# Attention over sorted edges: where tile offsets, last-node factors and the weighting are handled

**Trace summary.** The page is one execution under the profiler, slowest core; times in us unless marked ns, Lnnn a source line. Parts: engine busy times, 40 slices in busy tenths (PEclk is TensorE's granted clock), DMA queues, the critical chain, the costliest instruction groups (busy, mean ns, idle before and its releaser), DMA issues. The chain is left out here.

```text
span 3381.0 us, 43725 instructions
## 1 busy us (share of the span) xinstructions
PE 2374.7 (70%) x12844; PEld 1871.0 (55%) x12844; DVE 1917.2 (57%) x3796; ACT 1152.3 (34%) x2927; POOL 1702.5 (50%) x1586
## 2 busy tenths in 40 slices
PE   1786777777765078866999867777776879999000
PEld 1554555656544045545777655555554779999000
DVE  7755888888875022234332278888888641111436
ACT  0323555454533033321222244545554023333002
POOL 1046777777734511115720177777773007777322
PEclk9998999999986589988999989999999979999555
DMA  5326877777703221123333487777773022222213
GB/s 176 100 82 204 239 240 229 233 232 231 221 6 100 97 92 50 49 83 118 148 128 149 165 243 236 233 221 230 221 230 104 30 39 67 50 59 46 69 41 131
DMA packets 218126, 475.30 MB, mean 141 GB/s; under 512 B 54325, under 2 KB 102884, under 8 KB 213948
## 3 DMA queue, kind: packets, MB, share of 16 engines
q0 software_dynamic: 95776, 256.51, 26.3%
q1 hardware_dynamic: 122140, 216.27, 19.1%
HBM read 368.67 MB, written 103.95 MB: 140 GB/s over the span
## 5 line engine op out<-in xcount | busy, mean ns | idle before, releaser
L853 POOL DMA_INDIRECT kv<-kvr_d,step_rel x440 | 495.9, 1127 | 357.3 <-POOLq L85 211.7
L949 PE MATMUL pm<-kv,pick 128*128 128x264 f32 (+1 forms) x1760 | 519.1, 446 | 181.2 <-issue 173.7
L853 POOL DMA_INDIRECT kv<-kv_d,step_src x440 | 497.6, 1131 | 154.6 <-issue 124.7
L949 PEld LDWEIGHTS pm<-kv,pick 128*128 128x128 f32 x1760 | 364.4, 217 | 273.6 <-issue 209.4
L936 PE MATMUL pq<-acc,hot 128*128 x1760 | 442.8, 397 | 56.8 <-ACT hot L884 52.5
L936 PEld LDWEIGHTS pq<-acc,hot 128*128 128x128 f32 x1760 | 348.6, 201 | 134.9 <-issue 81.0
L610 POOL DMA_INDIRECT sort_d<-gpair,gplace x256 | 254.0, 992 | 288.0 <-POOLq L85 167.0
L2272 POOL DMA_INDIRECT rs<-gs_d,pair x256 | 260.6, 1018 | 84.1 <-issue 84.1
L1000 DVE TENSOR_TENSOR prod<-pq,kv 128x1024 f32<-128x1024 f32 x220 | 268.7, 1221 | 53.3 <-DMA kv<-kv_d,step_src 20.7
L1029 DVE SCALAR_TENSOR_TENSOR acc<-acc,keep,pm 128x264 f32 (+1 forms) x440 | 211.4, 481 | 125.1 <-PE pm L949 120.0
L891 ACT ACTIVATE gap<-iota,step_neg 128x128 f32<-128x128 f32 x880 | 278.6, 391 | 0.0
(11 more groups left out here) (427 smaller groups left out, 3875.8 us busy)
## 6 DMA issues: line engine op xcount, KB each, us to landing
loc<-loc_d SPq DMA_DIRECT2D x220, 256.0 KB, 4.5
kvr_d<-stage SPq DMA_DIRECT2D x25, 2048.0 KB, 6.4
y_d<-y SPq DMA_DIRECT2D x100, 128.0 KB
ybuf<-y_d SPq DMA_DIRECT2D x5, 2560.0 KB, 12.5
tab<-tab_d SPq DMA_DIRECT2D x336, 32.2 KB
row<-low_d SPq DMA_DIRECT2D x32, 256.0 KB, 3.2
w<-in_W SPq DMA_DIRECT2D x2, 4096.0 KB
xs_d<-bare POOLq DMA_DIRECT2D x1, 7482.0 KB, 34.7
```

The lines of the kernel that those rows point to most:

```text
L853: g.indirect_dma_start(kv[:, s % (RG * Q), 0:2 * D], None, kv_d, bass.IndirectOffsetOnAxis(idx_all[:, s:s + 1], 0), bounds_check=k_rows - ...
L949: ins = pe.matmul(pm[n % 3][:, 0:W], pick[:, m % 2, 2 * i + r, :], kv[:, s, D:D + W], start=(r == 0), stop=(r == 1))
```

**Old kernel.**

| What | Before |
|---|---|
| median of three runs | 3376.22 us |
| profiled execution, time / span | 3382.68 / 3381.0 us |
| busy: PE, DVE, ACT, POOL | 70%, 57%, 34%, 50% |
| 500 to 900 us: busy PE, DVE, ACT, POOL | 300.2, 353.9, 212.0, 309.4 us |
| 400 to 800 us: DVE waits ahead of line 1029 for line 949 | 34.7 us, 34 times |
| 400 to 800 us: busy in lines 1059, 1062, 1083, 1090 | 4.5, 2.5, 2.5, 2.5 us |
| gathers, issue to landing, median | 4.3 us |

**Task.**

```python
score = jnp.einsum('ehd,ehd->eh', q[dst], k[src]) * SCALE
mx = jax.ops.segment_max(score, dst, num_segments=n)
ex = jnp.exp(score - mx[dst])
denom = jax.ops.segment_sum(ex, dst, num_segments=n)
msg = (ex / denom[dst])[:, :, None] * v[src]
h_new = jax.ops.segment_sum(msg, dst, num_segments=n)
```

**Patch.** Tile numbers are stored as column offsets (tile times 264) and each engine loads a round's eight into one of two sets of registers; VectorE loads them a slot ahead of the round's first addition, behind the weighting. The weighting moves ahead of a group's second addition. The last-node one-hot row and the diagonal are made by ScalarE, the difference of maxima is folded into the exponential's bias, and the "plus one" of the factor is two more small products on TensorE, so that VectorE scales straight from PSUM. The turn of the shifted scores moves ahead of the next group's query picks. The score scale goes into the query weights and bias, and the gathers' bound is written to a register once.

```diff
@@ setup @@
-                done(e.tensor_copy(k.step_block[:, :], pair[0:1, :]))
+                done(e.tensor_scalar(k.step_block[:, :], pair[0:1, :], float(D + H), None, ALU.mult))
...
+                e.wait_ge(s_wqkv, 16)
+                done(e.tensor_scalar(wqkv[:, :, 0:D], wqkv[:, :, 0:D], QSCALE, None, ALU.mult))
@@ project0 @@
+                        e.tensor_scalar(b[:, 0:D], b[:, 0:D], QSCALE, None, ALU.mult).then_inc(s_bq, 1)
+                        e.wait_ge(s_bq, 1)
@@ edge_attention @@
...
-        nregs = [0]
+        flat = acc[:, :, :].rearrange("p t w -> p (t w)")
 
         def nodes(eng, regs, n):
 
-            nc.reg_load(regs, k.step_block[0:1, 8 * n:8 * n + 8])
-            return [eng.snap(r, min_val=0, max_val=NT - 1) for r in regs]
+            nc.reg_load(regs[n % 2], k.step_block[0:1, 8 * n:8 * n + 8])
+            return [eng.snap(r, min_val=0, max_val=(NT - 1) * (D + H)) for r in regs[n % 2]]
 
         def regs_of(eng, name):
             k.nsem += 1
-            return [eng.alloc_register(f"{name}{k.nsem}_{j}") for j in range(8)]
+            return [[eng.alloc_register(f"{name}{k.nsem}_{i}_{j}") for j in range(8)] for i in range(2)]
 
         with k.block() as block:
 
             @block.gpsimd
             def _(g):
+                k.nsem += 1
+                last_row = g.alloc_register(f"last_row{k.nsem}")
+                g.reg_mov(last_row, k_rows - 1)
                 for n in range(NG):
                     if n >= RG:
                         g.wait_ge(s_mm, 2 * (n - RG) + 2)
@@ -852,7 +866,7 @@
                         s = n * Q + r
                         g.indirect_dma_start(kv[:, s % (RG * Q), 0:2 * D], None, kv_d,
                                              bass.IndirectOffsetOnAxis(idx_all[:, s:s + 1], 0),
-                                             bounds_check=k_rows - 1, oob_is_err=True).then_inc(s_g[n % RG], 16)
+                                             bounds_check=last_row, oob_is_err=True).then_inc(s_g[n % RG], 16)
 
             @block.sync
             def _(sp):
@@ -904,12 +918,24 @@
                     if n + 1 < NG:
                         hot_gap(n + 1)
                     if t:
-                        a.wait_ge(s_fall, t)
-                        a.activation(shrink[0:heads, :], fall[0:heads, :], ACT.Exp, scale=scale).then_inc(s_shr, 1)
+                        if t >= 2:
+                            a.wait_ge(s_f, t - 1)
+                        a.activation(lastgap[0:heads, :], k.iota[0:heads, :], ACT.Abs, bias=k.lastloc[0:heads, t - 1:t],
+                                     scale=-1.0).then_inc(s_lgap, 1)
+                        a.wait_ge(s_met, t)
+                        a.activation(shrink[0:heads, :], met[0:heads, :], ACT.Exp, scale=-1.0,
+                                     bias=chain[0:heads, (t - 1) % 2, 2 * CS - 1:2 * CS]).then_inc(s_shr, 1)
                     if 0 <= m < NG:
                         pick_gap(m)
                     if n + 1 < NG:
                         hot_one(n + 1)
+                    if t:
+                        a.wait_ge(s_lgap, t)
+                        a.activation(lasthot[0:heads, :], lastgap[0:heads, :], ACT.Relu, scale=-1.0, bias=k.one[0:heads, 0:1]
+                                     ).then_inc(s_last, 1)
+                        a.wait_ge(s_shr, t)
+                        a.activation(diag[0:heads, 0:heads], k.ident[0:heads, 0:heads], ACT.Copy, scale=shrink[0:heads, 0:1]
+                                     ).then_inc(s_diag, 1)
                     if 0 <= m < NG:
                         pick_one(m)
                     if t is not None:
@@ -918,13 +944,14 @@
                             s = (t * CS + half * 8) % (RG * Q)
                             ins = a.activation(kv[:, s:s + 8, 2 * D:2 * D + heads],
                                                pd[:, 0:R].rearrange("p (h s) -> p s h", s=CS)[:, half * 8:half * 8 + 8, :],
-                                               ACT.Exp, scale=scale)
+                                               ACT.Exp)
                         ins.then_inc(s_ex, 1)
 
             @block.tensor
             def _(pe):
                 regs = regs_of(pe, "node")
                 node = [None]
+                pe.wait_ge(s_const, 3)
 
                 def query(n):
                     if n % 4 == 0:
@@ -934,7 +961,7 @@
                         pe.wait_ge(s_prod, n - 1)
                     for r in range(Q):
                         ins = pe.matmul(pq[n % 2][:, r * D:(r + 1) * D], hot[:, n % 2, r * P:(r + 1) * P],
-                                        tile_of(acc[:, 1:, 0:D], node[0][n % 4 * 2 + r // 2]), start=True, stop=True)
+                                        flat[:, W0:][:, bass.ds(node[0][n % 4 * 2 + r // 2], D)], start=True, stop=True)
                     ins.then_inc(s_q, 1)
 
                 def messages(m):
@@ -959,9 +986,15 @@
                     if n % 4 == 2 and n >= 10:
                         pe.wait_ge(s_ex, t)
                         pe.wait_ge(s_diag, t - 1)
-                        pe.matmul(pf, lasthot[0:heads, :], diag[0:heads, 0:heads], start=True, stop=True).then_inc(s_f, 1)
+                        pe.wait_ge(s_last, t - 1)
+                        pe.matmul(pf, ones8[0:heads, :], unit[0:heads, 0:heads], start=True, stop=False)
+                        pe.matmul(pf, lasthot[0:heads, :], lessid[0:heads, 0:heads], start=False, stop=False)
+                        pe.matmul(pf, lasthot[0:heads, :], diag[0:heads, 0:heads], start=False, stop=True).then_inc(s_f, 1)
                     if 0 <= n - 6:
                         messages(n - 6)
+                    if n % 4 == 1 and n >= 5:
+                        pe.wait_ge(s_dif, t)
+                        pe.transpose(pd[:, 0:R], dif[0:R, :], k.ident[0:R, 0:R]).then_inc(s_dt, 1)
                     if n + 1 < NG:
                         query(n + 1)
                     if n % 4 == 3 and n >= 3 and t < NC:
@@ -970,7 +1003,7 @@
                         if t:
                             pe.wait_ge(s_ex, t)
                         if t >= 2:
-                            pe.wait_ge(s_fac, t - 1)
+                            pe.wait_ge(s_res, 2 * t - 2)
                         pe.matmul(pt[0:R, :], cs[:, t % 2, :], k.ident[:, :], start=True, stop=False)
                         pe.matmul(pt[0:R, :], k.ident[0:R, 0:R], tab[0:R, t % 2, 3 * P + 4:TW], start=False, stop=True
                                   ).then_inc(s_t, 1)
@@ -978,17 +1011,17 @@
                         pe.wait_ge(s_ends, t)
                         pe.matmul(p8, k.rowhead[0:R, 0:heads], ends[0:R, :, :].rearrange("p s f -> p (s f)"), start=True,
                                   stop=True).then_inc(s_p8, 1)
-                    if n % 4 == 1 and n >= 5:
-                        pe.wait_ge(s_dif, t)
-                        pe.transpose(pd[:, 0:R], dif[0:R, :], k.ident[0:R, 0:R]).then_inc(s_dt, 1)
 
             @block.vector
             def _(e):
                 regs = regs_of(e, "sum_node")
-                node = [None]
+                node = [None, None]
                 e.memset(none[:, :], -BIG).then_inc(s_first, 1)
                 e.memset(acc[:, 0, :], 0.0).then_inc(s_first, 1)
                 e.memset(acc[:, 1:, D:], 0.0).then_inc(s_first, 1)
+                e.memset(ones8[:, :], 1.0).then_inc(s_const, 1)
+                e.memset(unit[0:heads, 0:heads], 1.0 / heads).then_inc(s_const, 1)
+                e.tensor_scalar(lessid[:, :], k.ident[0:H, 0:H], -1.0, None, ALU.mult).then_inc(s_const, 1)
                 e.wait_ge(s_first, 3)
 
                 def multiply(n):
@@ -1019,10 +1052,8 @@
                                     ALU.mult).then_inc(s_vm, 1)
 
                 def add(m, i):
-                    if m % 4 == 0 and i == 0:
-                        node[0] = nodes(e, regs, m // 4)
                     n = 2 * m + i
-                    to = tile_of(acc, node[0][m % 4 * 2 + i])[:, 0:W]
+                    to = flat[:, bass.ds(node[m // 4 % 2][m % 4 * 2 + i], W)]
                     e.wait_ge(s_mm, n + 1)
                     if n:
                         e.wait_ge(s_add, n)
@@ -1054,12 +1085,10 @@
                     e.wait_ge(s_scan, 4 * t + 4)
                     e.sem_inc(s_chain, 1)
                     if t:
+                        if t >= 2:
+                            e.wait_ge(s_shr, t - 1)
                         e.scalar_tensor_tensor(met[0:heads, :], chain[0:heads, b, 0:1], k.link[0:heads, n:n + 1], held,
-                                               ALU.add, ALU.max).then_inc(s_first, 1)
-                        e.tensor_scalar(lasthot[0:heads, :], k.iota[0:heads, :], k.lastloc[0:heads, t - 1:t], None,
-                                        ALU.is_equal).then_inc(s_first, 1)
-                        e.wait_ge(s_first, 3 + 2 * t)
-                        e.tensor_tensor(fall[0:heads, :], held, met[0:heads, :], ALU.subtract).then_inc(s_fall, 1)
```

(51 more changed lines are left out.)

**Estimate beforehand.** VectorE barely sets the pace; after the change GpSimd's gathers bind. GpSimd's waits (35.1 us), last products (20) and tails (2 to 3 per layer), less setup (1 to 2), give about 59 us off 3376: 3317 us, range 3285 to 3348.

**Outcome.** Change in run time: -2.7%.

The kernel takes 3287.13 us after the change (median of four runs, 3274.91 to 3303.24), beside 3379.66 us before: the ratio is 0.9728, with a 95% interval of [0.9683, 0.9773], 92.5 us less. The profiled execution's span fell from 3381.0 to 3285.1 us, 95.9 us.

A forecast was written before the change was run, and what follows sets the result against it.

The forecast's parts named there:

- The direction and the limit: Attention layers: VectorE gets far more time than it can use, then GpSimd, at about 96% of its pace, binds; faster 0.88.
- The last-node work: VectorE in the attention layers: the last-node operations that leave it were 12.0 us per 400 us.
- The register load: VectorE, ahead of a round's first addition: costs 1.09 us idle per round and would hide under the weighting.
- I expect these holds to stay: GpSimd gathers meeting VectorE's weighting: still held until it ends (1.48 us, against 1.01 us plus 0.30 us).
- The term for GpSimd's waits: GpSimd waiting for TensorE to free rows: all 35.1 us over both layers vanish.
- the last product's lag behind the last gather: End of each layer: 15.6 us, against about 5.5 us needed plus landing; about 10 us per layer, 20 in all, saved.
- The tail: The last six groups of each layer on VectorE: 2 to 3 us per layer saved.
- Setup's cost: Scaling in setup: takes 1 to 2 us back.
- A register write less on GpSimd: GpSimd's bounds register write ahead of gathers: dropping it gives nothing, since the 0.30 us is issue.
- the weighting's order: Weighting ahead of the second addition: TensorE starts earlier, so most of 34.7 us waiting in additions per 400 us goes.

**Why the prediction held, and where its sum was off.**

**The direction and the limit were right.** The prediction said that VectorE sets the pace only just, that the change frees far more VectorE time than can be used, and that GpSimd's gathers then bind. That is the main cause of the outcome. Before, VectorE freed the ring of gathered rows so late that GpSimd waited 15.2 us in 400 us; after, it waits 1.2 us and issues 289 gathers instead of 271. The two attention layers give 88.3 of the profiled 95.9 us: about 22 us less idle time between gathers, 35 us of shorter gathers, 20 us of shorter lag of the last product behind the last gather, and 11 us of shorter tail behind that product. That gathers bind after the change was shown twice: with three gathers per group instead of four the kernel fell from 3287 to 3221 us, and with the same four gathers no longer held by the weighting to 3226 us. That VectorE bound before was shown from two sides. With its register load alone issued early (and the stored offsets that this needs), 65 us came off. With the weighting alone moved ahead, the gathers took 35 us less, but GpSimd's waits for the ring rose from 35 to 100 us and the time stayed at 3383 us. And since another engine binds now, the parts do not add up: with the load put back late, and all else changed, the kernel took 3279 us, no more than with the whole change. The last-node work moved to ScalarE had no run of its own.

**The register load was read rightly.** The profile puts the 1.09 us ahead of the first addition down to the pair sums. The prediction took it for the load of eight registers, hidden if it is issued under the weighting. In the trace of before those sums were ready 0.6 us before VectorE came free (median of 56 rounds, by the trace's modelled ends), so in most rounds they were not what it waited for. With the load alone moved, 65 us went; put back in the changed kernel, the gap came back at 1.06 us. That 65 is close to the load's own 59 us (1.09 us x 27 rounds x 2 layers) is partly luck: VectorE's waits for pair sums fell by 91.5 us in that run, and what ended the gain was the gathers' pace, with gathers that had themselves become 48 us shorter.

**The step that failed is "I expect these holds to stay".** A gather that GpSimd issues while the weighting runs is held: it ends only after it. The prediction booked nothing for these holds, since the weighting stays. Each gather's mean fell from 1.13 to 1.09 us, 34.9 us over 880 gathers, and the gathers now set the pace, so that came off the time. The miss is 33.5 us (92.5 measured, 59 forecast); this term is as large, and the smaller errors below about cancel. The weighting's new place is not needed for it: with the weighting put back in the changed kernel the mean stayed at 1.09 us, and with only the load moved it fell to between 1.07 and 1.08 us. But with only the weighting moved it fell to 1.09 us as well, where VectorE set the pace and it gave no time. A hold depends on where in the weighting a gather happens to be issued; why each of these edits shortens the holds, and which pattern gives the fewest, was not tested and stays open.

**The term for GpSimd's waits was too large.** Its 35.1 us were booked as if all could vanish. They count 52 gathers' idle time, and every gather shows 0.30 us ahead of it also when nothing is waited for: 15.6 of the 35.1 us could not go. All idle time between the gathers of a layer, whatever ended it, fell by 21.7 us over both layers, from 289.3 to 267.6 us.

**The end of the layers was in part sized well.** 10 us per layer were forecast for the last product's lag behind the last gather; it was 11.3 and 8.8 us. The tail, from last product to last addition, was forecast to lose 2 to 3 us per layer and lost 6.2 and 5.1 us. The weighting's place ahead of the second addition is worth that much here: with that order undone in the changed kernel the tail was 6 to 7 us per layer longer. Setup's cost of 1 to 2 us showed as the first gather 1.9 us later. 9.5 us of the profiled difference lie outside the layers, 6.4 of them between the two, a stretch that varied by 10.6 us over the eight profiled executions; no part of it is tied to the change.

**A register write less on GpSimd gave nothing, as forecast:** the idle time ahead of a gather is 0.30 us with it and without it.

**What the forecast left out: the weighting's order is worth nothing by itself.** Moved ahead alone it took as long as before (3383 us, ratio 1.0008): the wait for pair sums fell from 34.7 to 18.6 us in 400 us, and a wait of 25.9 us for the exponentials took its place. In the whole change the scores are turned ahead of the query picks, and that wait is 6.0 us; that the turn's place makes this difference is argued from the timeline and was not run by itself. The forecast had no term for this condition.

**What to carry to other kernels.**

Ask of a fast engine's relief how far the next engine is from binding: here GpSimd ran at 96% of its pace before the change, so the early register load alone gave 65 of the 92 us, putting it back in the changed kernel cost nothing clear of its scatter, and the next step is not on the engine that was relieved. An idle time's named releaser is only the last semaphore: where its producer ended long before, look for a register load or another instruction that isn't shown, and try moving it. An operation moved earlier needs its inputs moved earlier too, and a mean duration above the median (1.13 against 1.01 us for a gather here) is a term of the sum that another engine's schedule can change.

**What was not expected of the hardware.**

An indirect gather issued on GpSimd while VectorE does the weighting, a multiplication with both sources in SBUF, is held until that ends and 0.88 to 0.90 us more: up to 2.1 us, against 1.01 us. Of the 177 gathers that began in a weighting of the kernel before, more than 0.2 us ahead of its end, 176 were held; of the 300 that began so in the product, the reduction or the addition, none of which multiplies or adds two tiles that both lie in SBUF, none was. With one of the weighting's two sources in PSUM, and the same 1.21 us of VectorE, none of 158 was held. The Trainium skill, page "SBUF — State Buffer", section "Who interferes with whom", says that a VectorE instruction with two SBUF inputs contends with a GpSimd instruction that reads SBUF, and that one with at most one such input does not, outside the two-port performance modes. The trace agrees, if issuing a gather counts as reading SBUF, at 1.09 us for a mean gather in the first form and 1.01 us in the second.

A load of eight registers costs VectorE 1.06 to 1.09 us where it stands right behind a wait for VectorE's own last operation, and nothing that shows where it is issued behind a 1.2 us operation.
